# Second node stage of a graph network: five row buffers, statistics first, residual additions last

**Profile.** The page is one execution under the profiler, slowest core; times in us unless marked ns, Lnnn a source line. Parts: engine busy times, 40 slices in busy tenths (PEclk is TensorE's granted clock), DMA queues, the critical chain, the costliest instruction groups (busy, mean ns, idle before and its releaser), DMA issues. The chain is left out here.

```text
span 3272.7 us, 48095 instructions
## 1 busy us (share of the span) xinstructions
PE 2490.2 (76%) x10991; PEld 1884.2 (58%) x10992; DVE 1897.6 (58%) x4954; ACT 1402.5 (43%) x4253; POOL 1491.7 (46%) x1366
## 2 busy tenths in 40 slices
PE   1787776276767773479999995599999999738994
PEld 0444332255555553467777774477777777635773
DVE  9533322399999993331222213499999999842223
ACT  0232211255555541123333331488887788612331
POOL 4677777677777760000000000566666666233042
PEclk9899987599999996679999996799999999958997
DMA  4333333466666662050000001644444444213233
GB/s 142 103 132 128 123 115 111 141 185 183 184 185 184 184 150 84 0 104 1 0 0 0 0 1 41 243 129 126 126 125 125 126 126 125 50 50 97 64 110 94
DMA packets 186058, 343.61 MB, mean 105 GB/s; under 512 B 38129, under 2 KB 131866, under 8 KB 184736
## 3 DMA queue, kind: packets, MB, share of 16 engines
q0 software_dynamic: 79408, 220.16, 22.8%
q1 hardware_dynamic: 106589, 122.75, 12.5%
HBM read 247.00 MB, written 95.69 MB: 105 GB/s over the span
## 5 line engine op out<-in xcount | busy, mean ns | idle before, releaser
L1657 POOL DMA_INDIRECT e_got<-table,e_take x416 | 484.5, 1165 | 907.9 <-DVE e_take L1786 647.6
L814 POOL DMA_INDIRECT e_x<-table,e_rec x416 | 462.8, 1112 | 154.0 <-issue 110.3
L832 PE MATMUL e_pss<-e_msg_a,e_same 128*125 128x256 f32 x832 | 281.7, 423 | 242.9 <-PEq L829 242.9
L324 POOL DMA_INDIRECT edge_records<-records,put x392 | 377.2, 962 | 131.4 <-issue 96.4
L832 PEld LDWEIGHTS e_pss<-e_msg_a,e_same 128*125 128x125 f32 x832 | 164.2, 207 | 306.5 <-issue 281.8
L1290 ACT ACTIVATE m_hid<-m_psh,m_bn 128x375 f32<-128x375 f32 x320 | 178.6, 608 | 321.9 <-ACTq L1285 321.9
L361 PE MATMUL pr_psw<-M,r 128*128 128x512 f32 x392 | 216.9, 682 | 125.7 <-PEq L358 125.7
L851 ACT ACTIVATE e_prod<-e_x,e_rec 128x64 f32<-128x64 f32 x1248 | 308.8, 333 | 0.0
L1224 DVE SCALAR_TENSOR_TENSOR x_nodes<-m_pso,m_weights,x_nodes 125x256 f32 (+1 forms) x200 | 82.0, 476 | 375.6 <-DVEq L1220 375.6
L833 PE MATMUL e_pss<-e_msg_b,e_same 128*125 128x256 f32 x832 | 272.7, 412 | 0.0
L1704 PE MATMUL e_pss<-sums,e_same 128*125 128x256 f32 x832 | 254.1, 387 | 2.5 <-PEq L1701 2.4
(11 more groups left out here) (359 smaller groups left out, 5297.7 us busy)
## 6 DMA issues: line engine op xcount, KB each, us to landing
e_rec<-edge_records SPq DMA_DIRECT2D x104, 536.0 KB, 3.9
mw<-in_fW SPq DMA_DIRECT2D x16, 512.0 KB
ro_rows<-rows_by_expert SPq DMA_DIRECT2D x64, 128.0 KB, 2.1
out_by_expert<-ro_y SPq DMA_DIRECT2D x64, 128.0 KB, 1.7
e_x<-table,e_rec POOLq DMA_INDIRECT x416
e_got<-table,e_take POOLq DMA_INDIRECT x416
rows_by_expert<-sums SPq DMA_DIRECT2D x4, 1600.0 KB, 21.9
edge_records<-records,put POOLq DMA_INDIRECT x392, 2.4
```

Source lines behind the costliest of these rows:

```text
L324: pool.indirect_dma_start(S.rec, bass.IndirectOffsetOnAxis(put[e.slot][:, j:j + 1], 0), rec[e.slot][:, j, :], None).then_inc(out[e.slot], 16)
L814: pool.indirect_dma_start(x[e.slot][:, j, :], None, S.table1, bass.IndirectOffsetOnAxis(idx[:, j, D:D + 1], 0)).then_inc(x_in[e.slot], 16)
L832: nc.tensor.matmul(to, same[s][:, j, :], ma[s][:, j, C:C + D], start=True, stop=False)
L1657: pool.indirect_dma_start(got[s][:, j, C:C + T2], None, S.table2, bass.IndirectOffsetOnAxis(take[s][:, j:j + 1], 0)).then_inc(got_in[s], 16)
```

**Starting point.**

| what | us |
|---|---|
| median of 3 executions (3271.09 to 3274.27) | 3274.03 |
| profiled execution, its own time | 3274.56 |
| its span | 3272.7 |
| PE (TensorE) busy in the span | 2490.2 |
| DVE (VectorE) busy in the span | 1897.6 |
| ACT (ScalarE) busy in the span | 1402.5 |
| in the stretch from 1987 to 2062 us: PE busy | 32.49 |
| same stretch: DVE busy | 26.50 |
| same stretch: ACT busy | 14.10 |
| same stretch: granted TensorE clock | 0.55 |

**Computes.**

```python
def _layernorm(x, axis=-1, eps=1e-05):
    m = jnp.mean(x, axis=axis, keepdims=True)
    v = jnp.var(x, axis=axis, keepdims=True)
    return (x - m) / jnp.sqrt(v + eps)
...
    x = x + _L0_gnn_ref(_layernorm(x, axis=-1), edge_index, edge_attr_4, edge_attr_16, ...)
    x = x + _L0_ffn_ref(_layernorm(x, axis=-1)[None], ...)[0]
    x = x + _L1_gnn_ref(_layernorm(x, axis=-1), edge_attr_3, ..., edge_index)
    x = x + _L1_ffn_ref(_layernorm(x, axis=-1)[None], ...)[0]
    return x
...
        def _forward(atom_feature, edge_vector, weights, edge_index):
            ...
            x0, x1 = _split(atom_feature)
            s0, s1 = _lin(x0[src], x1[src], ls0, ls1)
            h0, h1 = _fctp(s0, s1, sh1, t1_00, t1_11, t1_01, t1_10)
            ...
            agg = jax.ops.segment_sum(msgs, dst, num_segments=atom_feature.shape[0])
            return atom_feature + agg
```

**Modification.** Each of the five chunks has a row buffer of its own, so no chunk waits for a store and the waits and counts on `row_free` are gone; the transposed rows have two buffers. VectorE takes the statistics of chunk 0, then those of all other 20 tiles, then norms chunk 0 and after it the other four, and adds h to x for all chunks behind the last norm. ScalarE takes two square roots, of chunk 0 and of the rest. TensorE transposes chunk c + 1 before it multiplies chunk c. The loops are written out. SyncE issues each store when its row is ready and waits once, for all five, at the end.

```diff
@@ -1466,91 +1466,103 @@
     with ExitStack() as loc:
         def tb(name, shape, dt=F32):
             return loc.enter_context(nc.sbuf_tensor("sn_" + name, shape, dt))
-        row = [tb(f"row{i}", [P, CT, T2]) for i in range(2)]
-        st, hT = tb("st", [P, CT, 9]), tb("hT", [128, 2, CN])
+        row = [tb(f"row{c}", [P, CT, T2]) for c in range(CHUNKS)]
+        st, hT = tb("st", [P, NT, 9]), [tb(f"hT{i}", [128, 2, CN]) for i in range(2)]
         pst = loc.enter_context(nc.psum_tensor("sn_pst", [128, 3, 512], F32))
         pso = loc.enter_context(nc.psum_tensor("sn_pso", [P, 3, 512], F32))
-        s_link, s_var, s_std, s_h, s_t, s_hT, s_d, s_row, s_tab, s_rowfree = (sem(n) for n in (
-            "dve_step", "variance", "deviation", "h_ready", "turned", "hT_ready", "vectors_in_psum", "row_ready", "table",
-            "row_free"))
+        s_link, s_var, s_std, s_h, s_t, s_hT, s_d, s_row, s_tab = (sem(n) for n in (
+            "dve_step", "variances", "deviations", "rows_normed", "chunks_turned", "hT_copied", "vectors_in_psum", "row_ready", "table"))
         with nc.Block() as block:
             @block.sync
             def _(sp):
                 rows = S.table2.rearrange("(p t) d -> p t d", t=NT)
-                def store(c, slot):
-                    sp.wait_ge(s_row, 1)
-                    sp.sem_inc(s_row, -1)
-                    sp.dma_start(rows[:, bass.ds(c * CT, CT), :], row[slot][:, :, :]).then_inc(s_tab, 16)
-                    sp.wait_ge(s_tab, 16 * c + 16)
-                    sp.sem_inc(s_rowfree, 1)
-                with sp.Fori(0, CHUNKS // 2) as it:
-                    for slot in range(2):
-                        store(it * 2 + slot, slot)
-                store(CHUNKS - 1, 0)
+                for c in range(CHUNKS):
+                    sp.wait_ge(s_row, c + 1)
+                    sp.dma_start(rows[:, c * CT:(c + 1) * CT, :], row[c][:, :, :]).then_inc(s_tab, 16)
+                sp.wait_ge(s_tab, 16 * CHUNKS)
 
             @block.vector
             def _(dve):
                 link = linker(dve, s_link)
-                dve.sem_inc(s_rowfree, 2)
-
-                def norm(c, slot):
-                    x, h = S.x[:, bass.ds(c * CT, CT), :], row[slot][:, :, 0:D]
-                    dve.wait_ge(s_rowfree, 1)
-                    dve.sem_inc(s_rowfree, -1)
-                    link(normalise(nc, dve, link, x, h, st, s_var, s_std))
-                    dve.sem_inc(s_h, 1)
-                    link(nc.vector.tensor_tensor(x, x, h, ALU.add))
-                with dve.Fori(0, CHUNKS // 2) as it:
-                    for slot in range(2):
-                        norm(it * 2 + slot, slot)
-                norm(CHUNKS - 1, 0)
+
+                def measure(lo, hi):
+
+                    for t in range(lo, hi):
+                        ins = nc.vector.bn_stats(st[:, t, 0:6], S.x[:, t, :])
+                    link(ins)
+                    for t in range(lo, hi):
+                        ins = nc.vector.bn_aggr(st[:, t, 6:8], st[:, t, 0:6])
+                    link(ins)
+                    nc.vector.tensor_scalar(st[:, lo:hi, 8:9], st[:, lo:hi, 7:8], LN_EPS, None, ALU.add).then_inc(s_var, 1)
+
+                def norm(lo, hi):
+
+                    for t in range(lo, hi):
+                        ins = nc.vector.tensor_scalar(row[t // CT][:, t % CT, 0:D], S.x[:, t, :], st[:, t, 6:7], st[:, t, 8:9],
+                                                      ALU.subtract, ALU.mult)
+                        if t % CT == CT - 1:
+                            ins.then_inc(s_h, 1)
+                measure(0, CT)
+                measure(CT, NT)
+                dve.wait_ge(s_std, 1)
+                link(nc.vector.reciprocal(st[:, 0:CT, 8:9], st[:, 0:CT, 8:9]))
+                norm(0, CT)
+                dve.wait_ge(s_std, 2)
+                link(nc.vector.reciprocal(st[:, CT:NT, 8:9], st[:, CT:NT, 8:9]))
+                norm(CT, NT)
+                dve.wait_ge(s_h, CHUNKS)
+                for c in range(CHUNKS):
+                    x = S.x[:, c * CT:(c + 1) * CT, :]
+                    nc.vector.tensor_tensor(x, x, row[c][:, :, 0:D], ALU.add)
 
             @block.tensor
             def _(pe):
-                def turn_in(slot):
-                    pe.wait_ge(s_h, 1)
-                    pe.sem_inc(s_h, -1)
-                    turn(nc, row[slot], S.ident, pst).then_inc(s_t, 1)
-
-                def out():
-                    pe.wait_ge(s_hT, 1)
-                    pe.sem_inc(s_hT, -1)
+                def turn_in(c):
+                    pe.wait_ge(s_h, c + 1)
+                    turn(nc, row[c], S.ident, pst).then_inc(s_t, 1)
+
+                def out(c):
+                    pe.wait_ge(s_hT, c + 1)
+                    if c:
+                        pe.wait_ge(s_row, c)
                     for j in range(CT):
                         o = (j % 2) * 256
-                        nc.tensor.matmul(pso[:, j // 2, o:o + C], hT[:, 0, j * P:(j + 1) * P], S.wd[:, 0, 0:C], start=True, stop=True)
-                        ins = nc.tensor.matmul(pso[:, j // 2, o + C:o + 3 * C], hT[:, 1, j * P:(j + 1) * P], S.wd[:, 1, :],
+                        nc.tensor.matmul(pso[:, j // 2, o:o + C], hT[c % 2][:, 0, j * P:(j + 1) * P], S.wd[:, 0, 0:C], start=True, stop=True)
+                        ins = nc.tensor.matmul(pso[:, j // 2, o + C:o + 3 * C], hT[c % 2][:, 1, j * P:(j + 1) * P], S.wd[:, 1, :],
                                                start=True, stop=True)
                     ins.then_inc(s_d, 1)
                 turn_in(0)
-                with pe.Fori(0, CHUNKS // 2) as it:
-                    for slot in range(2):
-                        out()
-                        turn_in(1 - slot)
-                out()
+                for c in range(CHUNKS):
+                    if c + 1 < CHUNKS:
+                        pe.wait_ge(s_hT, c + 1)
+                        turn_in(c + 1)
+                    out(c)
 
             @block.scalar
             def _(act):
-                def turned_in():
-                    act.wait_ge(s_t, 1)
-                    act.sem_inc(s_t, -1)
-                    turned(nc, pst, hT).then_inc(s_hT, 1)
-
-                def out(slot):
-                    act.wait_ge(s_d, 1)
-                    act.sem_inc(s_d, -1)
+                def deviation(lo, hi, n):
+                    act.wait_ge(s_var, n)
+                    nc.scalar.activation(st[:, lo:hi, 8:9], st[:, lo:hi, 8:9], ACT.Sqrt).then_inc(s_std, 1)
+
+                def turned_in(c):
+                    act.wait_ge(s_t, c + 1)
+                    if c >= 2:
+                        act.wait_ge(s_d, c - 1)
+                    turned(nc, pst, hT[c % 2]).then_inc(s_hT, 1)
+
+                def out(c):
+                    act.wait_ge(s_d, c + 1)
                     for b in range(3):
                         v, r = banks(pso, b)
-                        ins = nc.scalar.copy(row[slot][:, r, D:T2], v[:, :, 0:3 * C])
+                        ins = nc.scalar.copy(row[c][:, r, D:T2], v[:, :, 0:3 * C])
                     ins.then_inc(s_row, 1)
-                root(nc, act, st, s_var, s_std)
-                turned_in()
-                with act.Fori(0, CHUNKS // 2) as it:
-                    for slot in range(2):
-                        root(nc, act, st, s_var, s_std)
-                        out(slot)
-                        turned_in()
-                out(0)
-
+                deviation(0, CT, 1)
+                deviation(CT, NT, 2)
+                turned_in(0)
+                for c in range(CHUNKS):
+                    if c + 1 < CHUNKS:
+                        turned_in(c + 1)
+                    out(c)
 
 
 
```

**Estimate beforehand.** Stores were taken to bound the node stage: first issue near 2011 us, plus 10.5 us and four times 8.2 to 9 us, ends at 2054 to 2057.5 us, 9 to 12 us less; so 3264 us, range 3256 to 3269 us.

**Effect.** The kernel needs nearly the same time, 0.23% less.

| | us |
|---|---|
| kernel before, median of 16 | 3274.57 |
| kernel after, median of 16 (3263.75 to 3268.51) | 3267.24 |
| ratio, 95% interval | 0.9977 (0.9970 to 0.9985) |

The change makes the kernel 7.3 us faster, about 0.2%. The profiled execution has a span of 3266.1 us against 3272.7 us.

The account below looks back on a forecast made before the run.

Parts of the forecast that it names:

- 9 to 12 us: Second node stage: stores ending at 2054 to 2057.5 us, against 2066.3 us before, make it 9 to 12 us shorter.
- Queued stores keep the rate of one: Node stage's stores: queued ones follow one another without adding rates, 8.2 us each at up to 137 GB/s.
- the case of more engines: Node stage's stores: if queued stores share more engines and TensorE sets the end, the gain is up to 20 us.
- The first store is later: Node stage: statistics (7.5 us) and chunk 1's transposes (2.3 us) delay the first store's issue from 2001.3 to near 2011 us.
- The statistics of the other 20 tiles: Before the node stage's first norm: some 9 us more, about 1.5 us hidden by the old square-root wait, so 7.5 us.
- The second chunk's transposes: TensorE in the node stage: chunk 1's transposes, 2.3 us, now stand before chunk 0's products.
- TensorE does not set the end: Node stage: at most 2.3 us of transposes and 4.7 us of products per chunk, 7 us, less than a store's 8.2 us.
- The additions at the end cost nothing: VectorE in the node stage: additions, 7.5 us in all, move behind the last norm and end long before the stores.

**Why the prediction was right, and where its terms missed.**

The prediction was 3264 us with a range of 3256 to 3269 us; the kernel takes 3267.24 us, against 3274.57 us before. The gain of 7.3 us lies in the range and below the 9 to 12 us that the prediction had worked out. The main cause of the gain is the one it named, and the runs showed it. Before, the node stage was bound by its stores to DRAM, of 1.12 MB each, and by gaps between them, because VectorE began a chunk only when the store two chunks earlier had landed. With a row buffer for each chunk the stores follow one another, and the stage shrinks from 81.7 to 68.4 us. With five buffers alone, statistics and additions where they were, it shrinks to 61.4 us; with the loops written out but two buffers and all waits kept it stays at 80.5 us. So the row buffers are the cause (19.1 us), and the new order of the work takes part of it back (7.0 us).

Point by point:

- **Queued stores keep the rate of one.** The prediction took 8.2 us each and no gaps, 43 to 46.5 us from the first issue to the end. Measured were 45.1 us at mostly 119 to 137 GB/s, and 44.9 us with the buffers alone. That it is a limit of the engines on which a store runs was only argued from the steady rate. The traces show it: while stores alone ran, 0.31 of the 16 DMA engines were busy, which is five; with each store cut into 120 and 5 partitions it was 0.92, the rate rose to as much as 358 GB/s, and the stage lost another 22.9 us. The Trainium skill, page DMA: Bandwidth & Descriptors, section Why a DMA increments its semaphore by 16 and not by 1, says that a transfer is spread over the largest number of engines up to 16 that divides its outer dimension on both sides, which makes 5 for 125 partitions and 15 for 120. The measured shares of 0.31 and 0.92 agree with it. The prediction had put the case of more engines at a gain of up to 20 us; with the cut stores the stage is 36.2 us shorter than before, as TensorE, at the higher clock, needed 3.7 us per chunk and not 7.
- **The first store is later, but by less.** The prediction put it near 2011 us, 26.4 us into the stage; it was issued 23.3 us in (16.7 us before). The statistics of the other 20 tiles delayed the first norm by 6.6 us and not by 7.5 us. The second chunk's transposes, now ahead of the first products and taken as 2.3 us, add 2.1 us. But from the first transposes to the first store there are only 10.2 us, against 10.0 us before: from the first product to the copy of the results there are 3.2 us and not 4.7 us, as TensorE's granted clock rose from 1.2 to 2.4 GHz during them (0.50 of full from 2002 to 2006 us, 0.97 from 2006 to 2008 us, after TensorE had worked without a pause since 2002.3 us; before, it was 0.50 all through them), and some 0.4 us went from small waits. In all the forecast of the first store was 3.1 us too late.
- **TensorE does not set the end.** The forecast took at most 7 us per chunk against 8.2 us per store. The copies of results came 3.7 us apart, at the full clock, so the margin was wider than forecast.
- **The additions at the end cost nothing.** So it was: 7.1 us, over at 2012.5 us, 41 us before the stage ends.
- **What fails is the step left unsaid, that nothing else in the program changes.** The node stage gained 13.2 us, more than the 9 to 12 us forecast, and in the profiles 6.6 us were lost again outside it. Of those the second edge stage took 3.9 us: 796.0 us against 792.1 us, and 792.4 us in a second profile of the kernel before. Its code is the same, but lies at other instruction numbers. When padding instructions put it at the old ones on VectorE and ScalarE, and 256 further on TensorE, the stage took 793.3 us in one profile. That speaks for the place of the code; how it acts is not shown. The other 1.9 us, behind the edge stage, and 0.8 us, ahead of the node stage, lie within what these stretches differ by between the eight profiles (414.3 to 418.7 us behind; 3.3 us ahead in two profiles of the same kernel) and are not explained. The two errors, 13.2 us instead of about 10 and 6.6 us given back, partly cancel in the time. That it came within 3.3 us of the forecast is in this part luck.

The same effect decides far more than the prediction did. Five row buffers alone make the better node stage by 7.0 us, and the kernel took 3289.85 us with them, 22.6 us more than with the whole change. Its VectorE loop of the edge stage begins 35 instructions further on. The trace shows about five blocks of 8 KB of instructions loaded in each turn of the loop, and once a turn VectorE idle for up to 3.8 us and not 0.9 us; the edge stage takes 829.3 us. With 232 instructions of padding on VectorE behind the node stage, and nothing else changed, the stage took 792.0 us and the kernel 3255.57 us. That is 11.7 us faster than the measured change, with none of its new order. So part of what the measured change did well, and by luck, was to let the loop begin where it is not loaded again. The Trainium skill, page Runtime: NRT & Kernel Launch, section Instruction fetch mechanics, says that most engines hold two pages of 256 instructions, and that a jump to a page outside them must fetch it before it can go on. By that page a loop of 319 instructions fits or not by where it begins. The runs agree with this: it was loaded again in every turn when it began at 1506 and 1512, and not at 1471, 1482, and 256 places further on at 1738. They do not show where the pages begin. If it were at every 256th instruction of the compiled program, the loop from 1482 to 1800 would lie on three pages, and it was not loaded again.

**What to carry to other kernels.**

When stores with gaps bind a stage, count one transfer's time from the trace, and read from the busy share of the DMA engines how many one transfer uses (0.31, five of 16, here); if queued transfers use the same ones, the rate stays, and the stage is the first issue plus the sum of the transfers, and moving the first issue is worth its full time: taking all statistics first delayed it by 6.8 us and cost the stage 7.0 us. A partition count that leaves most DMA engines idle is worth cutting: 120 + 5 took 22.9 us more from the stage here, more than three times what the change itself saved the kernel. And a change in one stage moves the code of all stages behind it: compare the length of the unchanged stages in both traces, and where a long loop became slower, look for instruction transfers inside it before blaming the change.

**What the runs showed of the hardware that was not expected.**

- A VectorE loop of 319 instructions makes the edge stage up to 43.6 us (5.5%) longer by where it begins in the program: 792 us at 1482 and 1738, 829.3 us at 1506, 835.7 us at 1512. Most of the extra time lies at the jump back, once a turn, with 54 or 55 blocks of 8 KB of instructions loaded in 500 us and none otherwise.
- Even where no instructions are loaded in the loop, the stage differs by some 3 us with the place of the code: 796.0 us and 795.8 us with VectorE's loop at 1471, 792.1, 792.4 and 793.3 us at 1482, and 792.0 us at 1738. The code of other engines lay differently too; which one matters, and how, is not shown.
- Queued stores of 125 partitions moved 133 to 137 GB/s together, as one alone did, with 0.31 of the DMA engines busy; the same rows in stores of 120 and 5 partitions moved up to 358 GB/s, with 0.92 busy.
